# One third-order step and one Newton step in place of three Newton steps in the norm over heads, with a new instruction order

### Which function is being tuned?

```python
def _layernorm(x, g, b):
    mu = jnp.mean(x, axis=-1, keepdims=True)
    var = jnp.mean(jnp.square(x - mu), axis=-1, keepdims=True)
    return (x - mu) * jax.lax.rsqrt(var + LN_EPS) * g + b
...
q = (x1 @ Wq.T).reshape(B, N, H, D).transpose(0, 2, 1, 3)
k = (x2 @ Wk.T).reshape(B, M, H, D).transpose(0, 2, 1, 3)
v = (x2 @ Wv.T).reshape(B, M, H, D).transpose(0, 2, 1, 3)
q = _layernorm(q, ln_g, ln_b)
k = _layernorm(k, ln_g, ln_b)
q = q * SCALE
attn = jnp.einsum('bhnd,bhmd->bhnm', q, k)
```

### What was edited?

The mean's division is folded into the centring, which becomes one multiply-and-add; the first two Newton steps become one step of third order in four instructions, whose result is left without its factor of 0.375; the last Newton step and the last multiplication take that factor in. A norm has 14 VectorE instructions where it had 17. The four lists of `ORDER` are replaced (only their first lines are shown); the work on the other engines is the same.

```diff
-HEADS_NORM, ROTATED = 17, 4
+HEADS_NORM, ROTATED = 14, 4
...
 ORDER = {
     "pe": (
-        0, 1, 0, 2, 1, 0, 2, 2, 0, 1, 1, 0, 1, 1, 0, 3, 3, 0, 2, 1, 0, 2, 1, 0, 2, 1, 0, 1, 1, 0, 3, 1, 0,
...
+        1, 1, 0, 1, 1, 0, 2, 2, 0, 1, 1, 0, 1, 1, 0, 3, 2, 0, 1, 1, 0, 1, 1, 0, 2, 1, 0, 1, 1, 0, 1, 1, 0,
...
@@ -1094,7 +1093,7 @@
 
             def square_heads(h, j):
                 yield
-                act.wait_ge(*h.hln.at(ROTATED + HEADS_NORM * (1 - j) + 3))
+                act.wait_ge(*h.hln.at(ROTATED + HEADS_NORM * (1 - j) + 2))
                 act.activation(h.qk2[j], h.qk[j], ACT.Square).then_inc(h.squared.sem, 1)
 
             def gain_heads(h, j, dst, sig):
@@ -1457,14 +1456,31 @@
                 def over(t):
                     return t.rearrange("p (h o) -> p h o", o=1).to_broadcast([P, G, DK])
 
-                def newton(c):
+
+
+                def third_order(c):
 
                     yield
                     dve.wait_ge(*h.hln.at(c))
                     dve.tensor_tensor(h.qkt, h.qky, h.qky, ALU.mult).then_inc(h.hln.sem, 1)
                     yield
                     dve.wait_ge(*h.hln.at(c + 1))
-                    dve.scalar_tensor_tensor(h.qkt, h.qkt, -0.5, h.qkv, ALU.mult, ALU.mult).then_inc(h.hln.sem, 1)
+                    dve.tensor_tensor(h.qkt, h.qkt, h.qkv, ALU.mult).then_inc(h.hln.sem, 1)
+                    yield
+                    dve.wait_ge(*h.hln.at(c + 2))
+                    dve.scalar_tensor_tensor(h.qkt, h.qkt, -10.0 / 3.0, h.qkt, ALU.add, ALU.mult).then_inc(h.hln.sem, 1)
+                    yield
+                    dve.wait_ge(*h.hln.at(c + 3))
+                    dve.scalar_tensor_tensor(h.qky, h.qkt, 5.0, h.qky, ALU.add, ALU.mult).then_inc(h.hln.sem, 1)
+
+                def newton(c):
+
+                    yield
+                    dve.wait_ge(*h.hln.at(c))
+                    dve.tensor_tensor(h.qkt, h.qky, h.qky, ALU.mult).then_inc(h.hln.sem, 1)
+                    yield
+                    dve.wait_ge(*h.hln.at(c + 1))
+                    dve.scalar_tensor_tensor(h.qkt, h.qkt, -0.5 * 0.375 * 0.375, h.qkv, ALU.mult, ALU.mult).then_inc(h.hln.sem, 1)
                     yield
                     dve.wait_ge(*h.hln.at(c + 2))
                     dve.scalar_tensor_tensor(h.qky, h.qkt, 1.5, h.qky, ALU.add, ALU.mult).then_inc(h.hln.sem, 1)
@@ -1481,34 +1497,30 @@
                     dve.tensor_reduce(h.qks, src, AX, ALU.add).then_inc(h.hln.sem, 1)
                     yield
                     dve.wait_ge(*h.hln.at(c + 1))
-                    dve.tensor_scalar(h.qks, h.qks, 1.0 / DK, None, ALU.mult).then_inc(h.hln.sem, 1)
-                    yield
-                    dve.wait_ge(*h.hln.at(c + 2))
-                    dve.tensor_tensor(h.qk[j], src, over(h.qks), ALU.subtract).then_inc(h.hln.sem, 1)
+                    dve.scalar_tensor_tensor(h.qk[j], over(h.qks), -1.0 / DK, src, ALU.mult, ALU.add).then_inc(h.hln.sem, 1)
 
                 def invert(h):
                     yield
                     dve.wait_ge(*h.squared.at(2 - j))
                     dve.tensor_reduce(h.qkv, h.qk2[j], AX, ALU.add).then_inc(h.hln.sem, 1)
                     yield
+                    dve.wait_ge(*h.hln.at(c + 3))
+                    dve.tensor_scalar(h.qkv, h.qkv, 1.0 / DK, EPS, ALU.mult, ALU.add).then_inc(h.hln.sem, 1)
+                    yield
                     dve.wait_ge(*h.hln.at(c + 4))
-                    dve.tensor_scalar(h.qkv, h.qkv, 1.0 / DK, EPS, ALU.mult, ALU.add).then_inc(h.hln.sem, 1)
+
+                    dve.tensor_scalar(h.qkt.bitcast(I32), h.qkv.bitcast(I32), 1, None, ALU.logical_shift_right).then_inc(h.hln.sem, 1)
                     yield
                     dve.wait_ge(*h.hln.at(c + 5))
-
-                    dve.tensor_scalar(h.qkt.bitcast(I32), h.qkv.bitcast(I32), 1, None, ALU.logical_shift_right).then_inc(h.hln.sem, 1)
-                    yield
-                    dve.wait_ge(*h.hln.at(c + 6))
                     dve.tensor_scalar(h.qky.bitcast(I32), h.qkt.bitcast(I32), -1.0, float(0x5F3759DF),
                                       ALU.mult, ALU.add).then_inc(h.hln.sem, 1)
-                    yield from newton(c + 7)
+                    yield from third_order(c + 6)
+
+                def scale(h):
                     yield from newton(c + 10)
-
-                def scale(h):
-                    yield from newton(c + 13)
-                    yield
-                    dve.wait_ge(*h.hln.at(c + 16))
-                    dve.tensor_tensor(h.qk[j], h.qk[j], over(h.qky), ALU.mult).then_inc(h.hln.sem, 1)
+                    yield
+                    dve.wait_ge(*h.hln.at(c + 13))
+                    dve.scalar_tensor_tensor(h.qk[j], h.qk[j], 0.375, over(h.qky), ALU.mult, ALU.mult).then_inc(h.hln.sem, 1)
 
                 return centre, invert, scale
```

More of the change, by code:

```diff
@@ L118 @@
         "den_here": 12, "eps_added": 20, "exped": 12, "ffn_x": 2, "fq": 48, "gated": 4, "hT_here": 4, "headsT_here":
-        12, "heads_here": 12, "heads_turned": 12, "hidden": 4, "hln": 38, "hq_here": 4, "hq_turned": 4, "k4_here": 3,
+        12, "heads_here": 12, "heads_turned": 12, "hidden": 4, "hln": 32, "hq_here": 4, "hq_turned": 4, "k4_here": 3,
         "k4_rest_here": 3, "k_here": 3, "k_proj": 3, "max_here": 12, "mean_here": 20, "mixed": 12, "pT_here": 24,
@@ L1493, in invert @@
                     yield
-                    dve.wait_ge(*h.hln.at(c + 4))
+                    dve.wait_ge(*h.hln.at(c + 3))
                     dve.tensor_scalar(h.qkv, h.qkv, 1.0 / DK, EPS, ALU.mult, ALU.add).then_inc(h.hln.sem, 1)
                     yield
-                    dve.wait_ge(*h.hln.at(c + 5))
+                    dve.wait_ge(*h.hln.at(c + 4))
                     dve.tensor_scalar(h.qkt.bitcast(I32), h.qkv.bitcast(I32), 1, None, ALU.logical_shift_right).then_inc(h.hln.sem, 1)
                     yield
-                    dve.wait_ge(*h.hln.at(c + 6))
+                    dve.wait_ge(*h.hln.at(c + 5))
                     dve.tensor_scalar(h.qky.bitcast(I32), h.qkt.bitcast(I32), -1.0, float(0x5F3759DF),
                                       ALU.mult, ALU.add).then_inc(h.hln.sem, 1)
-                    yield from newton(c + 7)
+                    yield from third_order(c + 6)
+                def scale(h):
                     yield from newton(c + 10)
-                def scale(h):
-                    yield from newton(c + 13)
                     yield
-                    dve.wait_ge(*h.hln.at(c + 16))
-                    dve.tensor_tensor(h.qk[j], h.qk[j], over(h.qky), ALU.mult).then_inc(h.hln.sem, 1)
+                    dve.wait_ge(*h.hln.at(c + 13))
+                    dve.scalar_tensor_tensor(h.qk[j], h.qk[j], 0.375, over(h.qky), ALU.mult, ALU.mult).then_inc(h.hln.sem, 1)
                 return centre, invert, scale
```

### Where does the old version spend its time?

One profiled execution on the slowest core, in us unless ns is written; L12 is line 12 of the kernel. 1 busy time (PEld: TensorE's weight loads), 2 busy tenths in 40 slices (PEclk: granted clock), 3 DMA queues, 4 the chain that ended last, 5 costly groups with the idle time before them and its releaser, 6 DMA issues.

```text
span 734.7 us, 13948 instructions
## 1 busy us (share of the span) xinstructions
PE 556.7 (76%) x4890; PEld 385.5 (52%) x4890; DVE 530.6 (72%) x1520; ACT 326.4 (44%) x642; POOL 199.6 (27%) x312
## 2 busy tenths in 40 slices
PE   4788758766578959787976686666888797889984
PEld 2556636534335426644665364344453376777961
DVE  8658847799767568777787678897685676865733
ACT  2643346321175546425643552123855472355632
POOL 2302400210300350206534002021025012675543
PEclk9998569878799989968997797786999696699998
DMA  8995100000000000001100000000000000232225
GB/s 259 322 298 157 29 0 2 1 1 0 1 1 1 1 0 2 2 15 37 42 5 1 1 2 1 0 2 0 1 1 0 1 2 2 78 117 76 85 71 142
DMA packets 45555, 32.34 MB, mean 44 GB/s; under 512 B 4280, under 2 KB 43456, under 8 KB 45360
## 3 DMA queue, kind: packets, MB, share of 16 engines
q1 hardware_dynamic: 41104, 25.49, 12.5%
q0 software_dynamic: 2272, 4.92, 1.9%
q10 hardware_dynamic: 2112, 1.05, 0.5%
HBM read 13.83 MB, written 17.62 MB: 43 GB/s over the span
## 4 chain that ended last, share of the span: by engine, by line
PE 41%; DVE 33%; ACT 11%; issue 7%; POOL 4%; DMA 3%; DVEq 0%; SPq 0%; ACTq 0%; POOLq 0%
PE ps L643 5%; PE ps L624 5%; PE ps L687 5%; PE ps L984 4%; DVE s_row_max L1408 3%; PE ps L998 2%; DVE s_probs L1413 2%; ACT s_probs L1135 2%; DVE s_r L1377 2%; PE ps L906 2%; PE ps L911 1%; PE ps L655 1%; DVE s_st L1380 1%; DVE s_x L1389 1%; DVE s_work L1580 1%
## 5 line engine op out<-in xcount | busy, mean ns | idle before, releaser
L1954 POOL TENSOR_TENSOR s_rs<-s_mv,eps 128x1 f32<-128x1 f32 x80 | 17.0, 214 | 337.5 <-DVE s_mv L1383 337.3
L1408 DVE TENSOR_REDUCE s_row_max<-ps 128x16 f32<-128x1024 f32 x48 | 58.6, 1221 | 50.0 <-PE ps L643 49.8
L624 PE MATMUL ps<-tabs,s_probs 128*128 128x128 f32 x384 | 63.0, 297 | 16.9 <-ACT s_probs L1135 14.7
L1115 ACT ACTIVATE s_pT<-ps 128x512 f32<-128x512 f32 x96 | 55.5, 594 | 45.3 <-PE ps L624 44.8
L643 PE MATMUL ps<-s_k,s_q 64*64 64x256 f32 x768 | 62.1, 448 | 9.9 <-ACT s_q L1085 9.9
L624 PEld LDWEIGHTS ps<-tabs,s_probs 128*128 128x128 f32 x384 | 44.7, 149 | 37.6 <-ACT s_probs L1135 22.6
L1135 ACT ACTIVATE s_probs<-s_probs 128x1024 f32<-128x1024 f32 x48 | 50.6, 1055 | 25.0 <-DVE s_probs L1413 24.6
L1413 DVE TENSOR_TENSOR s_probs<-ps,s_row_max 128x1024 f32<-128x1024 f32 x48 | 58.7, 1222 | 1.3
L687 PE MATMUL ps<-s_v,s_pT 128*64 128x18 f32 x1536 | 55.2, 216 | 3.5 <-issue 1.4
L687 PEld LDWEIGHTS ps<-s_v,s_pT 128*64 128x64 f32 x1536 | 51.4, 144 | 11.5 <-issue 10.5
L1985 POOL TENSOR_SCALAR s_k<-s_kT,tabs 128x512 f32<-128x512 f32 x24 | 38.0, 1594 | 45.8 <-DVE s_kT L1442 28.7
(11 more groups left out here) (288 smaller groups left out, 1246.0 us busy)
## 6 DMA issues: line engine op xcount, KB each, us to landing
rows_io<-zero_rows SPq DMA_DIRECT2D x9, 1152.0 KB, 11.9
s_probs<-rows_io SPq DMA_DIRECT2D x39, 72.0 KB, 1.9
s_xin<-in_x SPq DMA_DIRECT2D x4, 256.0 KB, 4.7
s_cin<-in_ctx SPq DMA_DIRECT2D x4, 256.0 KB, 4.5
wgu<-in_wg SPq DMA_DIRECT2D x1, 1024.0 KB
wgu<-in_wu SPq DMA_DIRECT2D x1, 1024.0 KB
wo<-in_wo SPq DMA_DIRECT2D x1, 1024.0 KB
out_x<-s_work SPq DMA_DIRECT2D x4, 256.0 KB, 2.3
```

The lines of the kernel that those rows point to most:

```text
L624: ins = pe.transpose(h.ps[:, 2, tile(j)], h.probs[:, t % 2, 8 * part + 2 * j:8 * part + 2 * j + 2, :] .rearrange("p h k -> p (h k)"), ident)
L1115: act.activation(h.pT[:, t % 2, 4 * part:4 * part + 4, :].rearrange("p j q -> p (j q)"), h.ps[:, 2, :], ACT.Copy).then_inc(h.pT_here.sem, 1)
L1408: dve.tensor_reduce(h.row_max[:, t % 2, :], s3, AX, ALU.max).then_inc(h.max_here.sem, 1)
```

### How long did it take before?

| | us |
|---|---|
| median of three runs (lowest to highest) | 738.26 (736.45 to 738.98) |
| profiled execution | 736.68 |
| its span | 734.7 |
| TensorE matmul (PE) busy | 556.7 (76%) |
| VectorE (DVE) busy | 530.6 (72%) |
| ScalarE (ACT) busy | 326.4 (44%) |
| GpSimd (POOL) busy | 199.6 (27%) |

### What did the forecast say?

VectorE was taken to set a stream's pace in the queries' norms; about 0.7 us saved per norm, 5.5 us for eight, some 3.4 us on the path, nothing sure from the order, gave 735.0 us, range 726 to 743 us.

### Faster or slower?

Slower: a run takes 1.1% more time than it did.

The changed kernel takes 745.88 us (median of 10 runs, 741.88 to 748.73) against 737.53 us before (10 runs, 734.29 to 739.30): 1.1% slower, ratio 1.011, with a 95% interval of 1.0081 to 1.014. The profiled execution took 746.04 us, its span is 744.1 us and its mean granted TensorE clock 0.839 (0.855 before).

What follows compares the result with a forecast made beforehand.

Steps and rivals of the forecast that it cites:

- The step that failed: Both streams on all four engines: the new order keeps most of the gain, adds nothing sure; idle time may shift several microseconds.
- The way to slower: New interleaving delays one stream behind the other, or TensorE's clock sinks; end at 743 us; chance of slower 0.25.
- The first half: New interleaving makes one stream's score reductions or projections wait behind the other's; with the clock alternative, 743 us.
- The second half: TensorE's granted clock sinks a little below 0.855; with the waiting alternative, 743 us.
- VectorE's saving: Queries' norms in cross-attention: about 0.7 us less for one norm, 5.5 us of VectorE time for eight.
- The share of it on the path: Of the 5.5 us saved in eight norms, some 3.4 us lies on the path, by five waits in eight.
- five cases of eight: TensorE waits for the norm's last multiplication in five, 4.2 us in all; in three the other stream hides the norm.

### Why was the prediction wrong?

The kernel became slower by 1.1%, 745.88 us, where 735.0 us was forecast with a range of 726 to 743 us.

- **The main cause is the new instruction order, not the norm.** With the shorter norm alone, under the old order, the kernel took 735.78 us; with the old norm under the new order 747.23 us; with both 745.88 us. The order costs about 10 us with the new norm (745.88 against 735.78) and the norm gives about 1 us under either order (736.56 to 735.78; 747.23 to 745.88), which is not clear of the noise in either.
- **The step that failed** is the one that said the new order would keep most of the gain and add nothing of its own. It was put as an unknown of several microseconds either way, and then counted as nothing. A list of this kind sets, on each engine, which stream's next piece stands in front; TensorE and VectorE at 76% and 72% busy leave time to be lost that way. What the runs showed in its place is a cost of 12 us from the new lists behind 97 us: with the old ones put back from there on, the kernel took 733.59 us. The extra time sits in stages that come out long wherever the new lists stand, whichever norm or filler they hold: the two feed-forward stages 41.3 and 40.3 to 40.6 us against 39.4 to 40.0 and 37.4 to 38.5, the start of the second pass 76.9 to 77.8 us against 72.3 to 74.7, and, less clearly, cross-attention of the first pass 50.3 to 50.4 us against 46.7 to 49.2.
- **The way to slower was named, its size and its two halves were not right.** The prediction gave 743 us for an order that makes one stream's scores or projections wait behind the other's, or lets the clock sink. The first half is what the runs bear out: the waits of the score reductions for TensorE at the start of the second pass went from 11.2 us (short norm, old order) to 15.6 us, those of VectorE in the first feed-forward from 3.4 to 5.8 us. In the longest of them, 6.99 us where the kernel before had 4.17, the other stream's value projection stood on TensorE in front of the queries that the scores needed, and its values in front of them on ScalarE. The second half happened too, 0.839 against 0.855, but it is not the whole of what sets the orders apart: with small matmuls put into TensorE's waits the profiled clocks were 0.856 under the new order and 0.870 under the old, and the times 745.60 and 732.08 us; without them, under the old order, the short norm took 735.78 us at 0.853. That the lower clock of the changed kernel has some share in the 10 us is not excluded. Under the new order these matmuls raised the clock of the second feed-forward stage from 0.67 to 0.79 and left it at 40.6 us (40.3 without).
- **VectorE's saving was sized well.** 5.5 us was forecast for eight norms. The means of all groups of a norm add up to 6.23 us before (17 instructions) and 5.58 us with the short norm under the old order (14), 0.65 us for one and 5.2 us for eight, without the issue gaps; VectorE's busy time, in which overlapping instructions count once, fell by 4.2 us. The centring that is fused with the mean's division cost nothing more (680 ns against 688 for the subtraction).
- **The share of it on the path was put too high.** 3.4 us was forecast, since TensorE waits for the norm's last multiplication in five cases of eight. With the short norm under the old order it still waited in five cases, and these waits fell from 4.2 to 3.3 us together, by 0.9 us. The norm alone moved the median by 0.8 us; the interval of its ratio, 0.9952 to 1.0023, is from 3.5 us faster to 1.7 us slower, so 3.4 us is at its very edge. That TensorE waits for an instruction does not say that the wait shrinks by all that the instruction's chain saves. Where the rest of the saving went is not shown.

What stays open: which of the four lists holds the bad choices. They were only tried together, over stretches of time; the one wait followed above has a part on TensorE and a part on ScalarE. Those small matmuls raised the clock of the first causal stage from 0.79 to 0.95 under the new order and shortened it from 53.8 to 49.6 us, and yet the median of the whole kernel fell by only 0.3 us: in the traces 3.4 us came back in stages ahead of the small matmuls, behind the causal stage and in the experts, and why they grew is not shown.

### What carries over to other kernels?

When a change comes with a rearranged instruction order, count the order as a change of its own, with a range of its own (here it cost 10 us where the norm gave about 1), and take the two apart: empty pieces that keep the old lists valid add no instruction and gave the answer in one run. Compare the stages of several traces, cut at the same instructions, before believing one pair, and count a run with half of the lists among them: it showed that two of the five long stages are less sure than they looked. A lead of 7 us in the first stage and 3.6 us of loss in the causal stage were both in the first pair of traces, and neither belonged to the order. A low clock beside a long stage may be the sign of the waits and not their cost; fill the waits and see whether the stage gets shorter.

### What did the runs show of the hardware?

The causal attention stage of the first pass follows the granted clock nearly in a line, under either order: 49.6 us at 0.95, 50.2 at 0.92, 51.6 at 0.87, 52.6 at 0.83 and 53.8 at 0.79. The same lists, with another norm ahead of them, got 0.78 and 53.9 us or 0.91 and 50.2 us in this stage of the second pass. The feed-forward stage, in which VectorE is busy 35 of 40 us, hardly moves with it: under the old lists it took 39.8 us at 0.83 and 40.0 us at 0.69, and under the new ones in the second pass 40.3 us at 0.67 and 40.6 us at 0.79.

A short VectorE instruction took 1.37 us in place of 0.23 while GpSimd made a wide addition. In the timeline of the changed kernel (start, length, engine and line):

```profile
80.09 1.56 POOL L1997 TENSOR_SCALAR s_k<-s_kT,tabs 128x512 f32<-128x512 f32 x1
81.34 0.22 DVE L1468 TENSOR_TENSOR s_work<-s_work 128x64 f32<-128x64 f32 x1
81.60 1.37 DVE L1471 SCALAR_TENSOR_TENSOR s_work<-s_work 128x64 f32<-128x64 f32 x1
81.61 2.50 POOL L1986 TENSOR_TENSOR s_resid<-s_x,bp 128x512 f32<-128x512 f32 x2
83.00 1.19 DVE L1474 SCALAR_TENSOR_TENSOR s_work<-s_work 128x64 f32<-128x64 f32 x1
84.23 0.23 DVE L1480 TENSOR_TENSOR s_work<-s_work 128x64 f32<-128x64 f32 x1
```

These two, and one of 0.59 us at 400.49 us beside a wide GpSimd tensor-scalar, are why the means of L1471 and L1474 are 368 and 391 ns where their like in the Newton step take 224. The Trainium skill, "SBUF — State Buffer", section "SBUF: two separate sides", tells of a port pair that VectorE and GpSimd share as "an exclusive lock, not a bandwidth split", held for the whole instruction; it counts there a VectorE instruction with two SBUF inputs against a GpSimd one that reads SBUF. The two stretched instructions, 1.37 and 1.19 us beside 2.50 us of GpSimd for two additions, agree with it. The instruction ahead of them does not show it: L1468, at 81.34 us, kept its 0.22 us inside a GpSimd tensor-scalar of the same width (L1997), and of the ten short instructions of the norm that ran wholly inside one of these in this trace nine took 0.22 to 0.23 us.
